# Cross attention with 8-wide heads: two sweeps of float32r score matmuls instead of one of float32 with transposes

### What does this kernel compute?

```python
q, k, v = x @ Wq, ctx @ Wk, ctx @ Wv          # 16 heads, 8 wide
s = einsum(q, k) * 8 ** -0.5                  # per head: tokens x 77 keys
y = softmax(s) @ v                            # over the 77 keys (layer 3: masked)
x = layernorm(x + y @ Wo)
```

### What was edited?

Within this function the order of work is replaced. q and k are each split into a float32r high part and the float32r rest, and sixteen SBUF-to-SBUF transfers per lane (sixteen for all keys) lay four combinations of the parts of a head group's 32 rows on the four quarters of the partitions. A first sweep makes the scores with tokens on partitions, one float32r matmul per unit, only for the maxima, sixteen slots ahead. GpSimd splits the maxima into parts, TensorE turns them. A second sweep makes the scores with keys on partitions (three runs of 128, 128 and 52 keys for each head group, all tokens of a lane at once), adds the negated maxima by a second float32r matmul, and ScalarE takes the exponential straight into the operand of the weighing. Weighing takes the four head groups in turn into four column groups of one bank, and then the sums of the probabilities the same way against a matrix of ones into another. VectorE takes the reciprocal of the sums (128 x 512) and multiplies once per lane. The projection gives tokens on partitions directly, without a copy and a turn of y.

```diff
...
+    QUARTERS = 4
+    Q_PARTS, K_PARTS = (0, 0, 1, 1), (0, 1, 0, 1)
...
+    PER = RUNS * GROUPS
+    UNITS = nt * GROUPS
+    LEAD = 16
+    RING = 2 * GROUPS
+    SLOTS = PER * len(L)
...
+    WEIGH_AT, DIVIDE_AT, PROJECT_AT, STEPS_AT, TURN_X_AT, X_AT = 1, 2, 3, (4, 5, 6, 7, 9), 10, 11
...
+    def run(s):
+        j, i = divmod(s, PER)
+        return j, i // GROUPS, i % GROUPS
+    def maxima_in(s):
+        n = s + LEAD
+        if not 0 <= n < SLOTS:
+            return []
+        j, i = divmod(n, PER)
+        return [(j, u) for u in range(UNITS) if u * PER // UNITS == i]
...
+        k_half = [k.tmp(f"k_half{a}", [P, LC], F32R) for a in range(2)]
+        q_half = [[k.tmp(f"q_half{j}_{a}", [P, T], F32R) for a in range(2)] for j in L[0:2]]
+        keys = k.tmp("key_parts", [P, GROUPS, LC], F32R)
+        q = [k.tmp(f"query_parts{j}", [P, GROUPS, T], F32R) for j in L]
+        kblock = [k.tmp(f"kblock{j}", [P, GROUPS, HG, CTX], F32R) for j in L]
...
+        of_head = k.tmp("keys_of_head", [P, RUNS, WIDE])
+        nmax = [k.tmp(f"nmax{j}", [P, nt, H]) for j in range(2)]
+        nmax_parts = [k.tmp(f"nmax_parts{j}", [P, nt, LOW + H], F32R) for j in range(2)]
+        nmaxT = [k.tmp(f"nmaxT{j}", [LOW + H, T], F32R) for j in range(2)]
+        head_of = k.tmp("head_of_key", [LOW + H, H, CTX], F32R)
...
+        pT = k.group["L2w1"][:, 0:RING * T].rearrange("p (r n) -> p r n", r=RING)
...
+        recip = k.group["L2w2"][:, 2 * T:3 * T]
...
+            @block.sync
+            def _(sp):
+                def spread(out, halves, pattern, done):
+                    for a in range(QUARTERS):
+                        for g in range(GROUPS):
+                            sp.dma_start(out[WIDE * a:WIDE * a + WIDE, g, :].bitcast(F32),
+                                         halves[pattern[a]][WIDE * g:WIDE * g + WIDE, :].bitcast(F32)).then_inc(S[done], 16)
+                sp.wait_ge(S["k_high"], 1)
+                sp.wait_ge(S["k_low"], 1)
+                spread(keys, k_half, K_PARTS, "k_parts")
+                for j in L:
+                    sp.wait_ge(S["q_high"], j + 1)
+                    sp.wait_ge(S["q_low"], j + 1)
+                    spread(q[j], q_half[j % 2], Q_PARTS, f"q_parts{j}")
...
+                for b in range(RUNS):
+                    for h in range(HG):
+                        at = BEFORE + b * P - h * CTX
+                        ins = pe.matmul(bank(4)[:, b * WIDE + h * DH:b * WIDE + h * DH + DH], mover[:, at:at + P],
+                                        w["ones"][0:CTX, 0:DH], start=True, stop=True)
+                ins.then_inc(S["ind_ps"], 1)
...
+                def maxima(j, u, n):
+                    t, g = divmod(u, GROUPS)
+                    if u == 0:
+                        pe.wait_ge(S[f"q_parts{j}"], 16 * QUARTERS * GROUPS)
+                        if j == 0:
+                            pe.wait_ge(S["kblock"], 1)
+                        else:
+                            pe.wait_ge(S["kblock_pool"], j)
+                    if n < 2:
+                        pe.wait_ge(S["q_low"], min(n, last) + 1)
+                    else:
+                        pe.wait_ge(S["max"], n - 1)
+                    ins = pe.matmul(bank(n % 2)[:, 0:SC], q[j][:, g, t * P:(t + 1) * P],
+                                    kblock[j][:, g, :, :].rearrange("p h n -> p (h n)"), start=True, stop=mask is None)
+                    if mask is not None:
+                        ins = pe.matmul(bank(n % 2)[:, 0:SC], k.one16[:, :], mrow[0:1, :, :].rearrange("p h n -> p (h n)"),
+                                        start=False, stop=True)
+                    ins.then_inc(S["scores"], 1)
...
+                def turn_maxima(j):
+                    if j == 0:
+                        pe.wait_ge(S["placed"], 1)
+                    pe.wait_ge(S["nmax_parts"], j + 1)
+                    if j >= 1:
+                        pe.wait_ge(S["nmaxT"], j)
+                    for t in range(nt):
+                        ins = pe.transpose(bank(6)[0:LOW + H, t * P:(t + 1) * P], nmax_parts[j % 2][:, t, :].bitcast(F32),
+                                           w["ident"])
+                    ins.then_inc(S["turned"], 1)
...
+                def scores_by_key(s):
+                    j, b, g = run(s)
+                    if s % PER == 0:
+                        pe.wait_ge(S["nmaxT"], j + 1)
+                    if s == 0:
+                        pe.wait_ge(S["head_of"], 2)
+                    if s >= 2:
+                        pe.wait_ge(S["exp"], s - 1)
+                    else:
+                        pe.wait_ge(S["q_low"], min(2 + s, last) + 1)
+                    rows = rows_of(b)
+                    out = bank(2 + s % 2)[0:rows, 0:T]
+                    pe.matmul(out, kblock[j][:, g, :, :].rearrange("p h n -> p (h n)")[:, b * P:b * P + rows], q[j][:, g, :],
+                              start=True, stop=False)
+                    heads = head_of[:, HG * g:HG * g + HG, :].rearrange("p h n -> p (h n)")[:, b * P:b * P + rows]
+                    pe.matmul(out, heads, nmaxT[j % 2][:, :], start=False, stop=True).then_inc(S["st"], 1)
+                def weigh(s):
+                    j, b, g = run(s)
+                    rows = rows_of(b)
+                    pe.wait_ge(S["exp"], s + 1)
+                    if b == 0:
+                        if j == 0:
+                            pe.wait_ge(S["placed"], RUNS)
+                            pe.wait_ge(S["ind"], 1)
+                        else:
+                            pe.wait_ge(S["outT"], j)
+                    first = s - g
+                    for out, left in ((bank(4), lambda g: VA[0:rows, b, g, j, :]), (bank(5), lambda g: of_head[0:rows, b, :])):
+                        for g in range(GROUPS):
+                            ins = pe.matmul(out[WIDE * g:WIDE * g + WIDE, 0:T], left(g), pT[0:rows, (first + g) % RING, :],
+                                            start=(b == 0), stop=(b == RUNS - 1))
+                    ins.then_inc(S["pv"], 1)
...
+                    for t in range(nt):
+                        ins = pe.matmul(bank(7)[:, t * P:(t + 1) * P], outT[:, j % 2, t * P:(t + 1) * P], wo, start=True, stop=True)
+                    ins.then_inc(S["end_y"], 1)
+                for s in range(-LEAD, SLOTS + X_AT + 1):
+                    for j, u in maxima_in(s):
+                        maxima(j, u, n)
+                        n += 1
+                    if turning(s, 2) is not None:
+                        turn_maxima(turning(s, 2))
+                    if 0 <= s < SLOTS:
+                        scores_by_key(s)
+                    v = s - WEIGH_AT - 1
+                    if 0 <= v < SLOTS and v % GROUPS == GROUPS - 1:
+                        weigh(v)
+                    if ended(s, PROJECT_AT) is not None:
+                        project(ended(s, PROJECT_AT))
...
+                act.wait_ge(S["k_ps"], 1)
+                act.activation(k_half[0][:, :], bank(4)[:, 0:LC], ACT.Copy).then_inc(S["k_high"], 1)
+                def high(j):
+                    act.wait_ge(S["q_ps"], j + 1)
+                    if j >= 2:
+                        act.wait_ge(S[f"q_parts{j - 2}"], 16 * QUARTERS * GROUPS)
+                    act.activation(q_half[j % 2][0][:, :], bank(j)[:, 0:T], ACT.Copy, scale=float(DH) ** -0.5).then_inc(S["q_high"], 1)
+                for j in L[0:2]:
+                    high(j)
+                for b in range(RUNS):
+                    act.wait_ge(S["placed_ps"], b + 1)
+                    act.activation(VA[:, b, :, :, :].rearrange("p g j n -> p (g j n)"),
+                                   bank((6, 7, 5)[b])[:, 0:GROUPS * len(L) * WIDE], ACT.Copy).then_inc(S["placed"], 1)
+                act.wait_ge(S["ind_ps"], 1)
+                act.activation(of_head[:, :, :].rearrange("p b n -> p (b n)"), bank(4)[:, 0:RUNS * WIDE], ACT.Copy).then_inc(S["ind"], 1)
+                for j in L[2:]:
+                    high(j)
...
+                for s in range(-LEAD, SLOTS + X_AT + 1):
+                    j = turning(s, 2)
+                    if j is not None:
+                        act.wait_ge(S["turned"], j + 1)
+                        if j >= 2:
+                            act.wait_ge(S["st"], PER * (j - 1))
+                        act.activation(nmaxT[j % 2][:, :], bank(6)[0:LOW + H, 0:T], ACT.Copy).then_inc(S["nmaxT"], 1)
+                    if 0 <= s < SLOTS:
+                        j, b, g = run(s)
+                        rows = rows_of(b)
+                        act.wait_ge(S["st"], s + 1)
+                        if s >= RING:
+                            act.wait_ge(S["pv"], (s - RING) // GROUPS + 1)
+                        out, src = pT[0:rows, s % RING, :], bank(2 + s % 2)[0:rows, 0:T]
+                        if mask is None:
+                            ins = act.activation(out, src, ACT.Exp)
...
                 k.have(dve, "const")
                 c = Chain(dve, S["step"])
```

(170 more changed lines are left out.)

85 lines of the change are left out of this document (17 added, 68 removed).

### Where does the old version spend its time?

The page is one execution under the profiler, slowest core; times in us unless marked ns, Lnnn a source line. Parts: engine busy times, 40 slices in busy tenths (PEclk is TensorE's granted clock), DMA queues, the critical chain, the costliest instruction groups (busy, mean ns, idle before and its releaser), DMA issues. The chain is left out here.

```text
span 1032.7 us, 11720 instructions; the slowest of 8 cores (1020.6 to 1032.7 us)
## 1 busy us (share of the span) xinstructions
PE 787.7 (76%) x3788; PEld 495.3 (48%) x3788; DVE 583.9 (57%) x1693; ACT 365.3 (35%) x956; POOL 285.3 (28%) x336
## 2 busy tenths in 40 slices
PE   3679999697859599995795204569969999679792
PEld 1454444385639455553595103447833333346451
DVE  1867666255798777773704796464443422365234
ACT  2247666342322277770122201235411111133331
POOL 1454444111355344440712563120000000021020
PEclk8679999898779699996797655869969999879775
DMA  8100000000000050000001200000000000000000
GB/s 207 61 0 1 1 1 1 0 1 1 1 0 1 0 215 1 1 1 0 1 1 64 99 0 0 1 1 1 1 0 1 0 1 0 1 0 2 1 1 5
DMA packets 6689, 17.48 MB, mean 17 GB/s; under 512 B 1924, under 2 KB 5124, under 8 KB 5732
## 3 DMA queue, kind: packets, MB, share of 16 engines
q1 hardware_dynamic: 6628, 16.73, 4.9%
HBM read 16.60 MB, written 0.13 MB: 16 GB/s over the span
## 5 line engine op out<-in xcount | busy, mean ns | idle before, releaser
L293 POOL TENSOR_TENSOR stats<-stats,minus_half 128x4 f32<-128x4 f32 (+2 forms) x47 | 45.2, 978 | 425.2 <-DVE stats L267 349.6
L1033 POOL TENSOR_TENSOR in_L2w<-in_L2w,inv 128x308 f32<-128x308 f32 x72 | 50.3, 699 | 82.4 <-DVE inv L1005 80.1
L2561 DVE TENSOR_SCALAR hT<-psum,in_vec 128x512 f32<-128x512 f32 x32 | 24.0, 751 | 82.3 <-PE psum L2475 82.3
L2475 PE MATMUL psum<-xm,in_L2w 128*128 128x512 f32 x128 | 64.6, 639 | 0.4 <-DVE xm L2551 0.4
L1689 POOL TENSOR_TENSOR prob<-prob,inv 128x308 f32<-128x308 f32 x64 | 44.7, 699 | 55.6 <-DVE inv L1668 54.2
L2486 PE MATMUL psum<-hT,in_L2w 128*128 128x512 f32 x128 | 58.7, 603 | 0.0
L996 DVE TENSOR_REDUCE nmax<-psum 128x4 f32<-128x308 f32 x72 | 34.0, 473 | 42.5 <-PE psum L848 29.1
L848 PE MATMUL psum<-kblock,qT 128*128 128x308 f32 x144 | 54.9, 467 | 4.0 <-ACT in_L2w L935 1.6
L2515 ACT ACTIVATE hT<-psum,in_vec 128x512 f32<-128x512 f32 x32 | 22.0, 687 | 96.6 <-PE psum L2475 96.6
L888 PE MATMUL psum<-in_L2w,placed_values 128*32 128x512 f32 (+3 forms) x120 | 52.3, 557 | 0.6 <-ACT in_L2w L951 0.6
L1584 PE MATMUL psum<-pT,in_L2w 128*128 128x512 f32 (+1 forms) x96 | 50.4, 609 | 0.0
(11 more groups left out here) (511 smaller groups left out, 1965.1 us busy)
## 6 DMA issues: line engine op xcount, KB each, us to landing
in_L2w<-in_L2w_dram SPq DMA_DIRECT2D x2, 2048.0 KB, 10.7
in_L1wi<-in_L1wi_dram SPq DMA_DIRECT2D x1, 2048.0 KB, 7.9
in_L1wo<-in_L1wo_dram SPq DMA_DIRECT2D x1, 2048.0 KB, 12.4
in_L<-in_L_dram SPq DMA_DIRECT2D x1, 1988.0 KB, 12.5
in_L<-in_L_dram SPq DMA_DIRECT2D x1, 1280.0 KB, 15.2
in_L<-in_L_dram SPq DMA_DIRECT2D x1, 1028.0 KB, 14.5
X<-in_x_dram SPq DMA_DIRECT2D x4, 256.0 KB, 5.1
in_rows<-in_rows_dram SPq DMA_DIRECT2D x1, 644.0 KB, 8.2
```

Of the source, the lines that this page charges most:

```text
L293: pool.tensor_tensor(st[j][0:n_rows, 0:tiles, 9], st[j][0:n_rows, 0:tiles, 8], k.half[0:n_rows, 0:tiles], ALU.pow).then_inc(S["ln_rs"], 1)
L1033: pool.tensor_tensor(prob[:, u % R, :, :], prob[:, u % R, :, :], rep(inv[:, u % R, :], 2, CTX), ALU.mult).then_inc(S["norm"], 1)
L2475: pe.matmul(ps[j][:, 1 + f % 2, :], W1[:, e, f * P:(f + 1) * P], xm[j][:, :], start=True, stop=True).then_inc(S["h_ps"], 1)
```

### How fast was the old version?

| what | us |
|---|---|
| time, median of 3 (lowest to highest) | 1034.68 (1034.19 to 1035.08) |
| profiled execution: its own time | 1034.52 |
| its span on core 5, the slowest (the eight cores: 1020.6 to 1032.7) | 1032.7 |
| busy in the span: PE, DVE, ACT, POOL | 787.7, 583.9, 365.3, 285.3 |
| layer 0's cross attention: first matmul to the last turned copy | 61.4 to 196.3 |
| its units, 70.4 to 187.0 (116.6 us): PE, DVE, ACT, POOL busy | 112.24, 75.29, 75.88, 48.58; granted clock 1.00 |
| layer 3's: first matmul to the last turned copy | 974.1 to 1011.4 |
| its units, 981.5 to 1002.0 (20.5 us): PE busy | 20.50; granted clock 0.64 |
| elsewhere: 160 float32r matmuls of 512 columns (L1123) | 40.1 busy |
| first and last units of layer 0: first exponential, last weighing ends | 72.65, 186.87 |

### What happened to the run time?

The kernel now needs 5.2% more time.

The changed kernel takes 1087.99 us (median of four, 1083.83 to 1093.26) against 1034.43: the ratio is 1.052, 95% interval 1.046 to 1.058. The profiled execution took 1093.26 us, with a span of 1091.5 us on core 4. Executions in which one die of four cores ran more than 1% longer than the other at a lower granted clock are left out of all times here.

What follows compares the result with a forecast made beforehand. TensorE sets the pace in layer 0's units, VectorE becoming as tight: 60 us instead of 114, first exponential about 101 instead of 72.65, stage 21 us gained; layer 3 loses about 2. Predicted 1015.5 us, range 998 to 1036.

Steps and rivals of the forecast that it cites:

- layer 0's units: Layer 0, first exponential to last weighing: 60 us allowed for 48 slots, against 114; TensorE needs about 58.
- The score pairs: Second sweep's scores: 96 float32r matmuls of 512 columns at 0.25 us each, 24 us.
- The weighing: Weighing in the units: 192 records of 512 columns, four column groups overlapping, 0.11 us each, 21 us.
- VectorE: In layer 0's units: keeps maxima, 30.2 us, gains a 3.4 us reciprocal per lane; with layernorm as tight as TensorE.
- TensorE's own sum: TensorE's need in layer 0's units: 24 us second sweep, some 10 us first sweep, 21 us weighing; about 58 us.
- The start of layer 0: Ahead of layer 0's units: 48 issues (22 us), two landings and 16 maxima; first exponential about 101 us instead of 72.65.
- Layer 3: Layer 3: 32 issues (14 us) stand bare before 12 short slots; it loses about 2 us.
- The rival: Strongest way to a slower kernel: transfers hold the queue twice as long, 80 exposed issues add 36 us, 1052 us; slower 0.15.

### Why was the prediction wrong?

The forecast was a gain, 1015.5 us; the kernel takes 1088.0. The mechanism of the slowdown, stated outright: **the two starts grew by 65.8 us (layer 0's from 11.2 to 50.0 us, layer 3's from 7.5 to 34.5), most of it spent waiting for transfers issued one after the other on one queue at 0.645 us each, and the units, which were to pay for that, gained only 12.6 us, because a 128-row and a 48-row matmul alternate in each score pair and their weight loads no longer overlap.** Cores 4 and 5 of the profiled execution ran much of the units at a granted clock of 0.81; on the other six the units gained 20 to 24 us. Making the 48-row matmul 128 rows high with zeros, and nothing else, took the time to 1056.4 us (31.6 less); issuing half of the transfers on ScalarE's queue, and nothing else, to 1064. The profiled execution missed the forecast by 77.8 us: 48.8 of these lie in layer 0's units, 19.3 in layer 3 and 10.4 in layer 0's start.

- *The score pairs: the step that failed.* The forecast took 0.25 us for each 512-column float32r matmul from a place where such matmuls of one shape follow each other. Here each score takes a 128-row matmul and a 48-row one that adds the negated maxima, and as the two alternate the next weight load waits until the matmul before is nearly through: 0.75 us a pair at a granted clock of 1.00 instead of 0.50, and 0.46 once both had 128 rows. Layer 0's units took 108.8 us (97.9 to 101.8 on the six cores) where 60 were forecast, and 78.5 with the equal rows. The Trainium skill, TensorEngine Tiling (Array Packing), Key Properties, says that changing the tiling mode drains TensorE. It doesn't say whether 48 rows after 128 are such a change; the 0.75 against 0.46 us would fit if they are.
- *The clock: a step left out.* All prices were taken at 2.4 GHz, a granted clock of 1.00. In layer 0's units it was 0.64 on average (0.75 to 0.79 on the six cores), where a pair of 512 columns costs 1.28 us in the stretches at 0.50, and in layer 3's it was 0.50, that is 1.2 GHz throughout. With equal rows the clock in layer 0's units was 0.89. At equal clocks the 48 pairs explain 14 us (0.29 x 48, at 1.00) to 20 us (0.43 x 48, at 0.50) of the 30 that core 4's units fell, or of the 19 to 23 on the six cores; the rest goes with the clock, and no run separates it further.
- *The weighing: right.* Four column groups do overlap with 512 columns: eight records take 0.88 us (values) and 0.97 (sums) at a granted clock of 1.00, against 3.8 in a row at the old 0.48. Twelve times both are 22 us; 21 were forecast. At the changed kernel's own clocks it was 38 us, and weighing twice as much still costs less than the 47 us of before.
- *VectorE: its time right, its place not.* The 128 x 512 reciprocal takes 3.35 us (3.4 forecast), but the forecast allowed no wait for it: at the end of a lane TensorE stands until reciprocal and product are done, 5.0 us in the changed kernel's units and 10.1 of 78.5 once the rows were equal. There it idled for 3.5 us after the first lane, and the granted clock fell from 1.00 to 0.50. TensorE's own sum was also loosely made: its terms, 24, 10 and 21 us, add up to 55, not 58.
- *The start of layer 0: right mechanism, wrong size.* Forecast were 48 issues of 0.45 us ahead of the first maximum; they cost 0.645, which is 9.4 of the 10.6 us by which the first exponential came later than forecast (111.6 against 101). That VectorE's low parts of lanes 2 and 3 hold the maxima was seen: moving them behind lane 0's maxima brought the first exponential nearly 10 us forward.
- *Layer 3: a loss of 2 us forecast, 21.3 measured.* All 32 issues (20.5 us, 14 forecast) stand bare there. The forecast counted on 12 us back without a term for them; the units gave 7.2, since the first sweep and the 12 slots, with no other lane to overlap, ran at 1.2 GHz.
- *The rival.* The way named for a slower kernel, transfers that hold the queue twice as long, pointed to one of the two causes at 1.4 times the price instead of 2; that the units would not shrink was not among the rivals.

With the equal rows, half of the transfers on a second queue and the later low parts together the kernel took 1037.9 us, 0.4% above the kernel before: without the slow pairs the two-sweep form only about pays for its starts. With the equal rows and three quarters of the transfers left out (and the products with the low parts with them) it took 1034.7 us, level with before. So transfers are not all of the starts: the first sweep of the first lane, 14.7 us from first maximum to first exponential, has no unit to overlap with, and the kernel before had 1.4 us there.

### What carries over to other kernels?

Price a matmul by its neighbours: before taking a rate from back-to-back rows of one shape, check that the new sequence keeps the number of rows, and fill up a short operand with zeros where it alternates with a full one. Read the granted clock beside every price, on more than one core. A rearrangement by many small transfers costs its issues, one after the other on one queue, before anything can start; count those ahead of the first consumer, in each call of a function, the single-lane one too. Gains in the units of a stage that runs twice must cover a start that is paid twice.

### What did the runs show of the hardware?

- A 32-partition transfer between places in SBUF held its queue 0.645 us, more than one of 128 partitions from DRAM did (0.52 us), though it carried a quarter of the bytes. Two queues issued side by side: eight transfers took 5.22 us on one and 5.12 us on the other in overlapping stretches, 63.98 to 69.20 and 66.36 to 71.48 us. The Trainium skill, DMA: Bandwidth & Descriptors, Issuing engines are not separate DMA queues, says that issuing on several engines saves only the issuing time, which is usually small beside the transfer; here the issuing was the cost, and a second queue was worth 11.7 us in layer 0's start.
- Alternating 128-row and 48-row float32r matmuls of 512 columns cost 0.75 us a pair at a granted clock of 1.00, 0.84 at 0.81 and 1.28 at 0.50; with 128 rows in both, 0.46 at 1.00 and 0.85 at 0.50.
- A granted clock of 0.81 appeared on cores 4 and 5 of the changed kernel's profiled execution, and on no core of the other profiled runs; it cost these cores 5 to 11 us in layer 0's units against the other six. The kernel with the alternating rows varied by 9.4 us between executions (1083.83 to 1093.26), the one with equal rows by 0.7 us (1055.85 to 1056.57). In each of the two long executions two cores had a mean clock of 0.78 to 0.79 and the longest spans; that it was the 0.81 in the second one too is likely, not shown.
